# A vision tower's mixture of experts: the gate's weights spread over the partitions by transfers through device memory instead of by matrix products

### What is the reference?

```python
def _L1_ffn_ref(x, gate_w, gate_b, w1, w2, w3):
    logits = jnp.einsum('bsd,de->bse', x, gate_w) + gate_b
    probs = jax.nn.softmax(logits, axis=-1)
    top_probs, top_idx = jax.lax.top_k(probs, 2)
    top_probs = top_probs / jnp.sum(top_probs, axis=-1, keepdims=True)
    dispatch = jnp.sum(jax.nn.one_hot(top_idx, n_experts, dtype=x.dtype) * top_probs[..., None], axis=-2)
    h1 = jnp.einsum('bsd,edh->bseh', x, w1)
    h2 = jnp.einsum('bsd,edh->bseh', x, w2)
    hidden = jax.nn.silu(h1) * h2
    expert_out = jnp.einsum('bseh,eho->bseo', hidden, w3)
    return jnp.einsum('bseo,bse->bso', expert_out, dispatch)
h = h + _L1_ffn_ref(_layernorm(h, axis=-1), ...)
```

### What does the change do?

- The constants `pick`, `sel`, `gsplit` and the wide `dispT` are gone, and so are the sixteen spread products. The gate's weights `gw` are turned directly and copied, halved, into `gateT` (16 partitions x 544).
- `gateT` is stored to device memory (35 KB). Then sixteen transfers, one per expert, read a row back and write it to 64 partitions (139 KB each, 2.23 MB in all). They go to the space of `t1` and `etx`, which the last part does not use otherwise. Three semaphores stand for pairs 0-1, 2-4 and 5-7.
- The products of five pairs are kept side by side. The weighting starts in the second half of the fifth pair. Products of the last three pairs are read by VectorE from PSUM, without ScalarE's copy, and the next down product waits for that reading.
- The gate's product stands behind one unit instead of two, and VectorE takes four of the gate's steps ahead of the first `hidden`.

```diff
+        gateT = sb("gateT", [E, T])
+        gate_rows = nc.dram_tensor("gate_rows", [E, T], F32, kind="Internal").ap()
...
-        DISPATCHED = {j: ((), (2 * j - 4,), (2 * j - 3,)) for j in range(2, PAIRS)}
-        GATED = min(DISPATCHED) - 1
...
+        GATED = 1
+        GROUP_OF = (0, 0, 1, 1, 1, 2, 2, 2)
+        WEIGHTED = {4: ((), (0, 1)), 5: ((2, 3, 4), (5, 6)), 6: ((7, 8), (9,)), 7: ((10, 11), ())}
...
+        def wide(j):
+            return t1[:, j, :] if j < HH else etx[:, :, :, :, :].rearrange("p s h a n -> p (s h a n)")[:, (j - HH) * T:(j - HH + 1) * T]
...
+            sp.wait_ge(s["d_sb"], 2)
+            sp.dma_start(gate_rows, gateT[:, :]).then_inc(s["d_sb"], 16)
+            sp.wait_ge(s["d_sb"], 2 + 16)
+            for e in range(E):
+                j, c = divmod(e, 2)
+                sp.dma_start(wide(j)[slot_rows(c), :], gate_rows[e:e + 1, :].to_broadcast([D, T])).then_inc(s[f"wide{GROUP_OF[j]}"], 16)
...
@@ ScalarE
-                if j >= PRODUCTS:
-                    act.wait_ge(s["e_w"], 2 * (j - PRODUCTS) + i + 1)
-                evac(product[:, 2 * (j % PRODUCTS) + i, :], bank[6 + i][:, 0:HALF]).then_inc(s["e_y"], 1)
+                evac(product[:, 2 * j + i, :], bank[6 + i][:, 0:HALF]).then_inc(s["e_y"], 1)
...
-                    if j >= 2 and u < 2:
+                    if 2 <= j < PRODUCTS + 2 and u < 2:
                         keep_product(j - 2, u)
-            for j in (PAIRS - 2, PAIRS - 1):
-                for i in range(2):
-                    keep_product(j, i)
+                    if j == GATED + 1 and u == 0:
+                        act.wait_ge(s["d_ps"], 1)
+                        nc.scalar.activation(gateT[:, 0:NT // 2 * R], bank[5][0:E, 0:NT // 2 * R], ACT.Copy, scale=0.5).then_inc(s["d_sb"], 1)
...
@@ VectorE
+            rest_turned(6)
             split_rest()
-            rest_turned(6)
...
             def weighted(d):
-                dve.wait_ge(s["e_y"], d + 1)
-                dve.wait_ge(s["db_ps"], d + 1)
+                j, i = divmod(d, 2)
+                dve.wait_ge(s[f"wide{GROUP_OF[j]}"], 16 * wide_loads(GROUP_OF[j]))
+                if j < PRODUCTS:
+                    dve.wait_ge(s["e_y"], d + 1)
+                    values = product[:, d, :]
+                else:
+                    dve.wait_ge(s["e_down"], d + 1)
+                    values = bank[6 + i][:, 0:HALF]
                 if d >= SHARES:
                     dve.wait_ge(s["e_acc"], d - SHARES + 1)
-                nc.vector.tensor_tensor(share[:, d % SHARES, :], product[:, d % (2 * PRODUCTS), :], bank[spread_bank(d)][:, 0:HALF], ALU.mult).then_inc(s["e_w"], 1)
+                nc.vector.tensor_tensor(share[:, d % SHARES, :], values, wide(j)[:, i * HALF:(i + 1) * HALF], ALU.mult).then_inc(s["e_w"], 1)
...
@@ TensorE
-                        pe.wait_ge(s["e_y"], 2 * (j - 1) + i + 1)
+                        pe.wait_ge(s["e_y"] if j - 1 < PRODUCTS else s["e_w"], 2 * (j - 1) + i + 1)
...
-                    last = mm_(bank[5][i * D:(i + 1) * D, c0:c0 + n], gsplit[:, t, :].bitcast(F32), keep)
+                    last = mm_(bank[5][i * D:i * D + E, c0:c0 + n], gw[:, t, :], keep)
...
-                    if j == 0 and place == 0:
-                        gate()
-                    for d in dispatched(j, place):
-                        dispatch(d)
+                        if n == 0:
+                            gate()
                 if j >= 1:
                     down(j - 1)
-                for d in dispatched(j, 2):
-                    dispatch(d)
                 if j == GATED:
                     dispatch_turned()
-            for d in (2 * PAIRS - 4, 2 * PAIRS - 3):
-                dispatch(d)
             down(PAIRS - 1)
-            for d in (2 * PAIRS - 2, 2 * PAIRS - 1):
-                dispatch(d)
```

More of the change, by code:

```diff
@@ L44, in vit_tower_kernel @@
     assert D == SL and S == 64 and B * HP == P and HW <= SL and B == 2 * GH * (NT - 1) + 2 and HID == P and C == 3
-    LOW = 32
     NORM_FILL = (4, 8, 6, 6)
@@ L138, in vit_tower_kernel @@
         rev = sb("rev", [P, E])
-        pick = sb("pick", [128, E])
-        sel = sb("sel", [128, E, D], F32R)
         twin = sb("twin", [128, D])
@@ L228, in vit_tower_kernel @@
         gth = sb("gth", [P, NT])
-        gsplit = sb("gsplit", [P, NT, D], F32R)
-        dispT = sb("dispT", [128, T], F32R)
+        gateT = sb("gateT", [E, T])
+        gate_rows = nc.dram_tensor("gate_rows", [E, T], F32, kind="Internal").ap()
         total = sb("total", [128, TP])
@@ L253, in vit_tower_kernel @@
             warm tokwT_ps tokwT_sb re_even re_odd pix_ps pix_even pix_odd tok_ps h_upd
-            wT_ps wT_sb ab_ps ab_sb pick gram_ps gram_even gram_odd ws_ps ws_sb rt wvo_ps wvo_sb vo_ps vo_hi vo_sb l1_ps l1_sb
+            wT_ps wT_sb ab_ps ab_sb gram_ps gram_even gram_odd ws_ps ws_sb rt wvo_ps wvo_sb vo_ps vo_hi vo_sb l1_ps l1_sb
             ln_st ln_mv ln_cen ln_std ln_rstd ln_xn ln_ps ln_xT
@@ L260, in vit_tower_kernel @@
             t_ps t_sb
-            w_hi w_lo x_hi x_hi_last x_lo g_ps g_sub g_exp g_step g_disp d_zero sel d_ps d_sb e1_ps e2_ps db_ps e_silu e_hid e_down e_y e_w e_acc e_fin h_turned h_sum
+            w_hi w_lo x_hi x_hi_last x_lo g_ps g_sub g_exp g_step g_disp wide0 wide1 wide2 twin d_ps d_sb e1_ps e2_ps e_silu e_hid e_down e_y e_w e_acc e_fin h_turned h_sum
             e_turn e_act e_dve stored""".split()
@@ L322, in col, with weighted_at, wide_loads @@
             return v.rearrange("(n a) -> n a", a=1)
-        DISPATCHED = {j: ((), (2 * j - 4,), (2 * j - 3,)) for j in range(2, PAIRS)}
-        GATED = min(DISPATCHED) - 1
[L327 to L334, removed]
+        GATED = 1
+        GROUP_OF = (0, 0, 1, 1, 1, 2, 2, 2)
+        WEIGHTED = {4: ((), (0, 1)), 5: ((2, 3, 4), (5, 6)), 6: ((7, 8), (9,)), 7: ((10, 11), ())}
+        assert len(GROUP_OF) == PAIRS
+        def weighted_at(j, place):
+            return WEIGHTED[j][place] if j in WEIGHTED else ()
+        def wide(j):
+            return t1[:, j, :] if j < HH else etx[:, :, :, :, :].rearrange("p s h a n -> p (s h a n)")[:, (j - HH) * T:(j - HH + 1) * T]
+        def wide_loads(group):
+            return 2 * GROUP_OF.count(group)
         xv = x.rearrange("b c (hp i) w -> c b hp (i w)", hp=HP)
@@ L771, in masked_values @@
                                             imgmask[:, :].unsqueeze(2).to_broadcast([P, GH, D]), ALU.mult)
-            pool.wait_ge(s["pick"], 2)
-            nc.gpsimd.tensor_copy(sel[:, :, :], pick[:, :].unsqueeze(2).to_broadcast([128, E, D])).then_inc(s["sel"], 1)
-            nc.gpsimd.tensor_tensor(twin[:, :], ident[:, 0:D], ident[:, D:2 * D], ALU.add).then_inc(s["sel"], 1)
+            nc.gpsimd.tensor_tensor(twin[:, :], ident[:, 0:D], ident[:, D:2 * D], ALU.add).then_inc(s["twin"], 1)
             pool.wait_ge(s["v_sb"], 1)
@@ L868, in _ @@
             dve.wait_ge(s["ident"], 2)
-            nc.vector.tensor_tensor(pick[:, :], ident[:, 0:E], ident[:, LOW:LOW + E], ALU.add).then_inc(s["pick"], 1)
-            dve.wait_ge(s["pick"], 1)
-            nc.vector.tensor_scalar(pick[:, :], pick[:, :], 0.5, None, ALU.mult).then_inc(s["pick"], 1)
             nc.vector.tensor_scalar(negid[:, :], ident[:, :], -1.0, None, ALU.mult).then_inc(s["negid"], 1)
[L873 to L876, removed]
             for k in range(0, NCH, 2):
@@ L1241, in _ @@
             ranks = rev[:, :].unsqueeze(1).to_broadcast([P, NT, E])
-            hidden(0)
-            hidden(1)
             dve.wait_ge(s["g_ps"], 1)
@@ L1248, in _ @@
             step(nc.vector.tensor_reduce(gr[:, :], gc[:, :, :], AX_X, ALU.max))
-            hidden(2)
+            hidden(0)
+            hidden(1)
             step(nc.vector.tensor_tensor(gs1[:, :, :], gc[:, :, :], over(gr), ALU.is_equal))
@@ L1254, in _ @@
             step(nc.vector.tensor_tensor(gs2[:, :, :], gd2[:, :, :], over(gr2), ALU.is_equal))
-            hidden(3)
+            hidden(2)
             step(nc.vector.tensor_tensor(gc[:, :, :], gs2[:, :, :], ranks, ALU.mult))
             step(nc.vector.tensor_reduce(gr[:, :], gc[:, :, :], AX_X, ALU.max))
-            hidden(4)
+            hidden(3)
             step(nc.vector.tensor_tensor(gs2[:, :, :], gc[:, :, :], over(gr), ALU.is_equal))
             step(nc.vector.tensor_tensor(gc[:, :, :], gs2[:, :, :], gs1[:, :, :], ALU.subtract))
-            hidden(5)
+            hidden(4)
             step(nc.vector.tensor_tensor(gs1[:, :, :], gs2[:, :, :], gs1[:, :, :], ALU.add))
@@ L1264, in _ @@
             step(nc.vector.tensor_tensor(gc[:, :, :], gc[:, :, :], over(gth), ALU.mult))
[L1265 to L1269, removed]
+            hidden(5)
+            nc.vector.tensor_tensor(gw[:, :, :], gc[:, :, :], gs1[:, :, :], ALU.add).then_inc(s["g_disp"], 1)
             def dispatch_rest():
                 dve.wait_ge(s["d_ps"], 1)
-                cp(dispT[0:D, NT // 2 * R:T], bank[5][D:2 * D, 0:T - NT // 2 * R]).then_inc(s["d_sb"], 1)
```

(27 more changed lines are left out.)

### What does the profiler show before the change?

How to read it: one execution, slowest core, us unless ns; L and a number is a source line. 1 busy time by engine, 2 the same in 40 slices (tenths; PEclk the granted TensorE clock), 3 DMA queues, 4 the chain that set the end, 5 groups by cost and what they waited for, 6 DMA issues and landing times.

```text
span 160.6 us, 5770 instructions
## 1 busy us (share of the span) xinstructions
PE 144.8 (90%) x2366; PEld 116.3 (72%) x2366; DVE 110.5 (69%) x306; ACT 87.2 (54%) x205; POOL 68.5 (43%) x146
## 2 busy tenths in 40 slices
PE   7799999989998868999999999999978789999981
PEld 7488878888467555876878788878867558777741
DVE  4423588887872895997988857765487876677651
ACT  3251844207459685787686775572256335554621
POOL 6876029226574639494672861120000003333420
PEclk9999999959999999999999999999999999999999
DMA  3921021999200000000000000000000000000001
GB/s 116 300 69 42 15 52 26 201 205 219 42 0 0 4 4 0 4 4 0 4 4 4 6 4 0 4 6 4 0 4 0 0 0 2 4 0 0 0 4 35
DMA packets 10221, 5.58 MB, mean 35 GB/s; under 512 B 5138, under 2 KB 9234, under 8 KB 10196
## 3 DMA queue, kind: packets, MB, share of 16 engines
q1 hardware_dynamic: 10144, 5.21, 14.3%
q10 hardware_dynamic: 52, 0.01, 0.0%
HBM read 5.08 MB, written 0.14 MB: 32 GB/s over the span
## 4 chain that ended last, share of the span: by engine, by line
PE 59%; DVE 21%; ACT 11%; issue 4%; DMA 2%; POOL 1%; DVEq 0%; ACTq 0%; POOLq 0%
PE bank L1304 51%; PE bank L1311 5%; DVE umax L1131 3%; PE bank L1308 2%; DMA region<-in_x_dram 2%; DVE smax L1075 2%; ACT etx L396 2%; ACT L405 2%; DVE usum L1144 2%; ACT region L565 1%; DVE stats L974 1%; ACT fe L589 1%; DVE sexp L1081 1%; DVE region L1227 1%; DVE ssum L1086 1%
## 5 line engine op out<-in xcount | busy, mean ns | idle before, releaser
L859 POOL TENSOR_TENSOR total<-total,fe 128x272 f32<-128x272 f32 x12 | 9.3, 771 | 39.0 <-DVE fe L1280 39.0
L675 ACT ACTIVATE region<-bank 128x272 f32<-128x272 f32 x32 | 12.4, 403 | 10.6 <-PE bank L1304 10.6
L1227 DVE TENSOR_TENSOR region<-region,bank 128x272 f32<-128x272 f32 x32 | 13.5, 437 | 4.1 <-ACT region L675 2.5
L830 POOL TENSOR_TENSOR etx<-etx,urec 128x272 f32<-128x272 f32 x16 | 10.4, 653 | 10.5 <-DVE urec L1146 10.5
L565 ACT ACTIVATE region<-bank,imgmask 128x512 f32<-128x512 f32 (+1 forms) x17 | 11.4, 684 | 3.7 <-PE bank L1304 3.7
L1144 DVE TENSOR_REDUCE usum<-fe 128x8 f32<-128x512 f32 x16 | 10.8, 676 | 3.6 <-ACT fe L589 3.1
L1131 DVE TENSOR_REDUCE umax<-bank 128x8 fp32r<-128x512 f32 x16 | 10.7, 666 | 3.3 <-PE bank L1304 3.1
L1304 PEld LDWEIGHTS bank<-sn,region 64*64 64x64 f32 x512 | 9.6, 134 | 4.2 <-issue 2.6
L1304 PE MATMUL bank<-sn,region 64*64 64x64 f32 x512 | 11.7, 224 | 0.5 <-ACT fe L589 0.3
L396 ACT ACTIVATE region<-bank 128x272 f32<-128x272 f32 (+1 forms) x19 | 8.3, 434 | 6.6 <-PE bank L1311 4.3
L820 POOL TENSOR_TENSOR sw<-sexp,srec 128x512 f32<-128x512 f32 x6 | 6.3, 1044 | 11.6 <-DVE srec L1088 11.6
(11 more groups left out here) (280 smaller groups left out, 382.5 us busy)
## 6 DMA issues: line engine op xcount, KB each, us to landing
w<-in_L_ffn_w_dram SPq DMA_DIRECT2D x5, 512.0 KB, 9.0
region<-in_x_dram SPq DMA_DIRECT2D x6, 256.0 KB, 4.3
region<-in_L_tok_W_dram SPq DMA_DIRECT2D x1, 192.0 KB, 3.4
wfx_a<-in_L_ffn_W_fx_dram SPq DMA_DIRECT2D x1, 128.0 KB
wx_a<-in_L_ffn_W_x_dram SPq DMA_DIRECT2D x1, 128.0 KB
wout<-in_L_ffn_W_out_dram SPq DMA_DIRECT2D x1, 128.0 KB, 2.3
out_dram<-xn SPq DMA_DIRECT2D x2, 64.0 KB, 1.7
wv<-in_L_ffn_W_v_dram SPq DMA_DIRECT2D x2, 16.0 KB
```

The lines of the kernel that those rows point to most:

```text
L675: nc.scalar.activation(silu[:, n % SILUS, :], bank[2 * n % RING][:, 0:HALF], ACT.Silu).then_inc(s["e_silu"], 1)
L830: nc.gpsimd.tensor_tensor(mine, mine, urec[:, t % 2, p, :].unsqueeze(2).unsqueeze(3).to_broadcast([128, H, 2, N]), ALU.mult).then_inc(s["u ...
L859: nc.gpsimd.tensor_tensor(mine, mine, share[:, d % SHARES, :], ALU.add).then_inc(s["e_acc"], 1)
L1227: nc.vector.tensor_tensor(hid[:, n % HIDS, :], silu[:, n % SILUS, :], bank[(2 * n + 1) % RING][:, 0:HALF], ALU.mult).then_inc(s["e_hid"], 1)
```

### What were the times without the change?

| what | before |
|---|---|
| time, median of 3 runs | 162.55 us (162.16 to 162.66) |
| the profiled execution's own time | 162.37 us |
| its span | 160.6 us |
| mean granted TensorE clock | 0.989 |
| TensorE busy, of the span | 144.8 us (90%) |
| VectorE busy | 110.5 us (69%) |
| ScalarE busy | 87.2 us (54%) |
| GpSimd busy | 68.5 us (43%) |
| 121.0 to 130.5 us: TensorE, VectorE busy | 7.65, 7.82 us |
| 130.5 to 152.0 us: TensorE, VectorE, ScalarE busy | 21.46, 14.88, 11.98 us |
| from issue to landing, the output's two large stores | 1.7 us, median |

### What did the forecast say?

TensorE was taken to bound the experts' loop, with a tail of dependent steps behind it. 1.5 + 0.3 + 2.2 - 1.2 = 2.8 us less, minus 0.2 us for the middle group: 162.55 - 2.6, or 160.0 us, range 158.6 to 161.9 us.

### Faster or slower?

Change in run time: -1.3%.

| what | before | after |
|---|---|---|
| time, median of 20 runs each | 163.55 us | 161.02 us |
| ratio, 95% interval | | 0.9865 (0.9842 to 0.9889) |
| first up product to the third pair | 10.18 us | 9.41 us |
| third pair to the seventh pair's down product | 19.97 us | 20.37 us |
| from there to the end of the span | 9.43 us | 7.79 us |

The kernel is 1.35% faster, about 2.2 us. Forecast were 160.0 us and 2.6 us less. Some executions of either kernel are slower as a whole, so the ratio takes the fast ones alone (medians 162.53 and 160.41 us), and the profiled execution after, with 162.91 us and a span of 161.1 us, is a slow one. Its first up product comes at 123.53 us, before at 121.02 us. TensorE was 3.2 us behind by 18.5 us, and 0.7 us of that came back before 60 us, ahead of all that the change touches. So only stretches counted from the first up product are compared here.

The account below looks back on a forecast made before the run.

Parts of the forecast that it names:

- The gate: Before the experts' loop: a gate that starts earlier and has two steps less should give about 0.3 us.
- The products in the loop: On TensorE: two spread products cost about 0.25 us with their handover; six pairs without them give 1.5 us.
- VectorE's crowding: Sixth pair: VectorE needs 4.2 us, TensorE 3.3 us; TensorE stands about 1.2 us, a little of it in the seventh.
- The transfers: Gate rows, 2.23 MB at 200 to 300 GB/s: hidden, last group there by 144 to 148 us, needed about 149 us.
- the middle group: Middle group of the row transfers: may be some tenths late; 0.2 us taken off the gain for it.
- The strongest way to a slower kernel: Transfers at 116 GB/s: last group at 156 us, VectorE holds hidden products 6 us, time 166 us; slower at 0.09.
- The tail: Behind the loop: fewer dependent steps, without four spread products before the last down product; its end 2.2 us sooner.
- Reading the last products from PSUM: In the tail: the last weighting needs no copy and no spread product; counted within the tail's 2.2 us.

### Why the prediction held, and which steps missed

The kernel became 2.2 us faster, 1.35%, where 2.6 us were forecast. The main cause is the sixteen spread products that TensorE no longer makes. Put back idle into the changed kernel, they cost 1.60 us (39.17 us from the first up product to the end against 37.57 us). The ratios, 0.9933 against 0.9865, differ by 1.1 us, with intervals wide enough for 1.6 us. The terms, one by one:

- **The gate, forecast 0.3 us, measured 0.77 us.** From the first up product to the third pair it went from 10.18 to 9.41 us. The direction held, the size did not. With the old order of the gate's steps put back 0.19 us were lost again, so about 0.58 us belong to the two steps that split the weights and are gone. They stood in a chain in which TensorE waited for VectorE, and took 0.55 us there with their gaps. The forecast had the steps, but too small.
- **The products in the loop, forecast 1.5 us from two of 0.125 us in each of six pairs.** The pairs that TensorE bounds went from 3.53 to 3.27 us, as forecast. From the third pair to the seventh pair's down product stand eleven of the sixteen products. They were worth 1.15 us with GpSimd's adds made small, and 0.79 us with the full adds, as in the last pairs TensorE waits for VectorE and they fall into the wait.
- **VectorE's crowding, forecast 1.2 us lost, nearly all in the sixth pair.** This is the step that failed. The forecast added up the recorded durations of four hidden products and five weightings, 4.2 us against 3.3 us of TensorE. (It took 0.49 us for a hidden product, where the rows it names have 0.44 us, and no working leads from 0.9 us too much to 1.2 us.) But durations on VectorE overlap. With the adds cut to 16 columns, seven such instructions in a row started every 0.36 us, so nine take about 3.2 us and fit. The crowding then cost 0.34 us, 0.15 us in the seventh pair and 0.19 us in the eighth. What was lost instead came from collisions with GpSimd. The fifth and sixth pair kept 3.26 and 3.27 us, and the seventh took 4.55 us. Ten weightings took 2.2 us more together than at 434 ns each (8 x 638 + 2 x 732 - 10 x 434 ns). Some took 1.04 us: they read product and weight both from SBUF while GpSimd added, and ended 0.30 us after the adds. With the adds cut all ten took 434 to 443 ns, the seventh pair took 3.42 us, and the loop was 1.39 us shorter. Moving the weights from PSUM to SBUF is what made the collision possible: before, every weighting had one input in PSUM and took 433 ns beside the same adds. The page SBUF — State Buffer of the Trainium skill, section "Who interferes with whom", says that a VectorE instruction with two SBUF inputs contends with a GpSimd instruction that reads SBUF, for a pair of ports that is an exclusive lock, and that the order of issue decides which of the two is blocked. The trace agrees: 1.04 us beside an add that had started, 0.43 us in a gap, 0.43 us from PSUM. Whether a weighting stood for the whole of the add is not shown. It ended 0.30 us behind it, less than the 0.43 us that it takes alone.
- **The transfers, forecast hidden, with 0.2 us for the middle group.** They were hidden: without them the stretches were the same to 0.01 us. They took 0.60 us each from issue to issue and moved 177 to 194 GB/s, slower than the forecast's span of 200 to 300 GB/s. The last bytes arrived at 149.0 us, and the last group was first used at 152.77 us. The strongest way to a slower kernel, late transfers, did not come up. The middle group has little slack: in one run it came 0.35 us late. The same page and section say that a DMA contends with no compute engine; the run without transfers agrees, with the long weightings unchanged at 1.04 us.
- **The tail, forecast 2.2 us, measured 1.64 us.** The forecast named the steps that fall away and gave one figure for all, without working. About 0.84 us are TensorE's time for the five products that stood in the tail (0.82 us with the products put back, 0.86 us with small adds besides). The other 0.8 us lie ahead of the last down product. It came 2.49 us behind the one before in the old kernel, and 1.66 us with idle products that wait for nothing. There the old trace shows TensorE standing 0.79 us for a weighting before the next spread product; no run put that wait back alone. Reading the last products from PSUM, which the forecast counted as a gain, brought none. With ScalarE's copies back the tail was 7.64 us against 7.79 us, because the last down product then waits for a copy, and in the changed kernel for a weighting behind two hidden products, which is no sooner.

In sum: the gate 0.77 us, the tail 1.64 us, and the loop -0.40 us, in which 1.39 us of collisions ate the gain of the products. That 160.0 us came out close is partly luck: the loss forecast for VectorE (1.2 us) was of the size of the real one, which had mostly another cause (1.39 us of collisions and 0.34 us of crowding), and the gate brought 0.5 us more than forecast and the tail 0.6 us less. Of the loop 0.16 us stay open. With idle products and small adds it took 20.13 us against 19.97 us in the old kernel. The difference stands in the eighth pair, ahead of the seventh's down product, and no run tells what holds it there.

### What carries over to other kernels?

When an operand moves from PSUM to SBUF, count how many SBUF inputs each VectorE instruction then has, and what GpSimd does meanwhile: here the same multiplication went from 0.43 to 1.04 us, and the collisions took back 1.39 us of the gain. Keep one input in PSUM, or let GpSimd's work stand elsewhere in time (neither was tried here beyond making the adds small). To see whether an engine is overbooked, count from start to start and not by durations: 0.36 us and not 0.43 us here. Taking a copy out is worth only as much as the wait that takes its place is shorter. Here the next product then waited for a weighting in VectorE's queue, and came 1.39 us behind the one before instead of 1.24 us.

### What did the runs show of the hardware?

- A VectorE multiplication of 128x272 with both inputs in SBUF took 1.03 to 1.05 us when GpSimd had started an add of 0.77 us ahead of it, and 0.43 us otherwise. It ended 0.30 us after the add.
- Sixteen transfers of 139 KB in one queue, each a row of 2,176 bytes read 64 times, were issued every 0.60 us and landed after 2.8 to 3.9 us. The store of 34 KB ahead of them landed after 1.6 us.
- Packed multiplications of 128x272 on VectorE are recorded with 0.43 us each, but started every 0.35 to 0.36 us.
- GpSimd's adds took 0.76 to 0.78 us each before; after, one of the twelve took 0.97 us.
- In the profiled execution after, four transposes of the first stage took 1.05 us where they took 0.59 us before, at a granted clock of 1.00 (2.4 GHz) in both records.
